# Late cross-attention of a two-layer decoder: another order of turns, maxima products, scores and value products

## The diff under test

The turn of a step's maxima goes from unit 3 to unit 1 of the next step (`TURN` is 1), after the scores of that unit; `turn_unit` gives the new places in the ring. The block of value products and the keep stay at unit 3 (`TOGETHER`). Ahead of the block, unit 3 now has its maxima product, two scores units instead of one, and the maxima products of units 4 and 5. Unit 4 has nothing left, and unit 5 one scores unit. ScalarE follows the same order. The number of products, exponentials and reductions is what it was, and so are the buffers and banks.

```diff
--- before.py
+++ after.py
@@ -43,7 +43,8 @@
 
 
 STEP = 2 * NKB
-TURN = 3
+TURN = 1
+TOGETHER = 3
 LAG = 10
 SLOTS_RING = 3
 LAST = STEPS - 1
@@ -54,7 +55,19 @@
 
 def turn_unit(i):
 
-    return (STEP + 1) * i if i < LAST else LAST_TURN + LAST + 1
+    return (STEP + 1) * i - 2 if i else 0
+
+
+def units_at(g):
+
+    u = g % STEP
+    return (g - LAG, g - LAG + 1) if u == TOGETHER else () if u == TOGETHER + 1 else (g - LAG,)
+
+
+def maxima_at(g):
+
+    u = g % STEP
+    return (g, g + 1, g + 2) if u == TOGETHER else () if u > TOGETHER else (g,)
 
 
 def score_unit(k):
@@ -1090,21 +1103,23 @@
             warm(6)
             for g in range(STEP * STEPS + LAG):
                 i, u = g // STEP, g % STEP
+                ahead = maxima_at(g) if i < STEPS else ()
                 if i < STEPS:
                     if g == LAG - 1:
 
                         pe.wait_ge(m["qlo"], 4)
                     if 1 <= g < 14:
                         warm(1, RING[2] if g < LAG else PV_BANK)
-                    if g < LAG or u != TURN + 2:
-                        maxima(g)
-                    if g >= LAG and u == TURN + 1:
-                        maxima(g + 1)
-                if g >= LAG:
-                    scores(g - LAG)
+                for at in ahead[0:1]:
+                    maxima(at)
+                for k in units_at(g):
+                    if 0 <= k < STEP * STEPS:
+                        scores(k)
+                for at in ahead[1:]:
+                    maxima(at)
                 if u == TURN and 1 <= i < STEPS:
                     turn_maxima(i - 1)
-                if u == TURN and 2 <= i < STEPS:
+                if u == TOGETHER and 2 <= i < STEPS:
                     block(i)
 
                 k = g - LAG
@@ -1198,11 +1213,12 @@
 
             for g in range(STEP * STEPS + LAG):
                 i, u = g // STEP, g % STEP
-                if g >= LAG:
-                    exps(g - LAG)
+                for k in units_at(g):
+                    if 0 <= k < STEP * STEPS:
+                        exps(k)
                 if u == TURN and 1 <= i < STEPS:
                     place_maxima(i - 1)
-                if u == TURN and 2 <= i < STEPS:
+                if u == TOGETHER and 2 <= i < STEPS:
                     keep(i)
                 if g - LAG == LAST_TURN:
                     place_maxima(LAST)
```

## The computation

```python
def _L1_xattn_ref(q, k, v, W_q, b_q, W_k, b_k, W_v, b_v, W_o, b_o):   # k = v = ctx_1024 [16,1500,128]
    D_K = 8                                                           # 16 heads
    qh = _split_heads(q @ W_q.T + b_q, bs)                            # [16,16,56,8]
    kh = _split_heads(k @ W_k.T + b_k, bs)                            # [16,16,1500,8]
    vh = _split_heads(v @ W_v.T + b_v, bs)
    scores = jnp.einsum('bhqd,bhkd->bhqk', qh, kh) / jnp.sqrt(jnp.float32(D_K))
    weight = jax.nn.softmax(scores, axis=-1)
    attn = jnp.einsum('bhqk,bhkd->bhqd', weight, vh)
    return attn.transpose(0, 2, 1, 3).reshape(bs, -1, 128) @ W_o.T + b_o

x = x + _L0_attn_ref(...); x = x + _L0_xattn_ref(...); x = x + _L0_ffn_ref(...)
x = x + _L1_attn_ref(...)
x = x + _L1_xattn_ref(_layernorm(x), ctx_1024, ctx_1024, ...)
x = x + _L1_ffn_ref(_layernorm(x), ...)
```

## Baseline

| | before |
|---|---|
| median of 3 runs | 207.73 us (207.7 to 208.07) |
| profiled execution, time | 207.17 us |
| its span, slowest core | 205.1 us (cores 204.4 to 205.1) |
| granted clock | 1.000 on all 8 cores |
| PE busy, 156 to 162 us | 6.00 of 6.00 us |
| DVE busy, 156 to 162 us | 4.69 us |
| ACT busy, 156 to 162 us | 4.07 us |

### One profiled run, no edit

One profiled execution on the slowest core, in us unless ns is written; L12 is line 12 of the kernel. 1 busy time (PEld: TensorE's weight loads), 2 busy tenths in 40 slices (PEclk: granted clock), 3 DMA queues, 4 the chain that ended last, 5 costly groups with the idle time before them and its releaser, 6 DMA issues.

```text
span 204.7 us, 4703 instructions; the slowest of 8 cores (204.4 to 205.1 us)
## 1 busy us (share of the span) xinstructions
PE 194.9 (95%) x1851; PEld 165.4 (81%) x1851; DVE 136.1 (67%) x360; ACT 126.7 (62%) x271; POOL 45.9 (22%) x52
## 2 busy tenths in 40 slices
PE   7989999899999999999998999999899999999995
PEld 7677978788899888889985675788788888778994
DVE  3563699876699787858735645667988888325322
ACT  5078667757276566564737749581377776775960
POOL 1039499991000000000020073102910000000000
PEclk9999999999999999999999999999999999999999
DMA  4999953100598060400000039999994000000000
GB/s 88 295 295 237 276 202 132 70 0 4 203 355 306 8 39 4 56 5 3 0 11 0 3 74 214 224 218 200 352 295 157 3 3 0 3 3 5 0 0 13
DMA packets 5782, 22.29 MB, mean 109 GB/s; under 512 B 1702, under 2 KB 2438, under 8 KB 4480
## 3 DMA queue, kind: packets, MB, share of 16 engines
q1 hardware_dynamic: 5328, 21.79, 39.0%
q10 hardware_dynamic: 432, 0.20, 0.5%
HBM read 17.22 MB, written 0.06 MB: 84 GB/s over the span
## 4 chain that ended last, share of the span: by engine, by line
PE 85%; DVE 11%; issue 1%; ACT 1%; ACTq 0%
PE PS L636 8%; PE PS L326 6%; PE PS L1021 6%; PE PS L659 5%; PE PS L1062 5%; PE PS L1050 5%; PE PS L661 5%; PE PS L660 5%; PE PS L615 4%; PE PS L616 4%; PE PS L617 4%; PE PS L1473 4%; PE PS L1464 4%; DVE ctxT L1228 3%; PE PS L942 2%; DVE plain L845 2%
## 5 line engine op out<-in xcount | busy, mean ns | idle before, releaser
L776 ACT ACTIVATE HL<-PS 125x512 fp32r<-125x512 f32 (+1 forms) x48 | 25.2, 542 | 26.2 <-PE PS L636 26.2
L861 DVE TENSOR_TENSOR HL<-PS,HL 125x512 fp32r<-125x512 f32 (+1 forms) x48 | 29.5, 623 | 9.0 <-ACT HL L776 7.5
L845 DVE CUSTOM_DVE_ANT_0 plain<-PS,plain,consts 128x500 f32<-128x500 f32 x42 | 30.3, 734 | 6.1 <-PE PS L617 5.9
L1228 DVE TENSOR_REDUCE ctxT<-PS 112x2 f32<-112x1000 f32 x24 | 27.9, 1194 | 4.9 <-PE PS L1021 4.8
L636 PEld LDWEIGHTS PS<-consts,plain 128*125 128x125 f32 x159 | 24.4, 186 | 2.5
L1197 ACT ACTIVATE plain<-PS 125x448 f32<-125x448 f32 x48 | 22.6, 547 | 5.3 <-PE PS L1050 5.0
L636 PE MATMUL PS<-consts,plain 128*125 128x128 f32 x159 | 25.1, 272 | 0.0
L787 ACT ACTIVATE plain<-plain,sums 128x1500 f32<-128x1500 f32 x14 | 21.7, 1547 | 4.2 <-DVE sums L853 4.2
L326 PE MATMUL PS<-ones 128*128 128x128 f32 x120 | 20.2, 302 | 1.1 <-DVE eps L1665 1.1
L659 PE MATMUL PS<-HL 125*128 125x512 f32 (+1 forms) x48 | 20.2, 421 | 0.8 <-DVE HL L861 0.6
L326 PEld LDWEIGHTS PS<-ones 128*128 128x128 f32 x120 | 18.3, 214 | 2.7 <-issue 1.1
(11 more groups left out here) (227 smaller groups left out, 361.7 us busy)
## 6 DMA issues: line engine op xcount, KB each, us to landing
weights_area<-in_experts SPq DMA_DIRECT2D x8, 1024.0 KB, 13.0
HL<-HL SPq DMA_DIRECT2D x20, 187.5 KB, 4.1
ctxT<-in_ctx_T SPq DMA_DIRECT2D x2, 750.0 KB, 17.5
plain<-in_bias SPq DMA_DIRECT2D x2, 750.0 KB, 18.4
weights_area<-in_ctx_V SPq DMA_DIRECT2D x2, 750.0 KB
weights_area<-in_fold SPq DMA_DIRECT2D x1, 1024.0 KB, 8.3
vo_w<-in_vo SPq DMA_DIRECT2D x1, 1024.0 KB, 27.0
HL<-plain SPq DMA_DIRECT2D x4, 187.5 KB, 3.9
```

The lines of the kernel that those rows point to most:

```text
L776: nc.scalar.activation(pH[k % 3][:, 0:width(g)], PS[0:KC, 2 + k % 3, 0:width(g)], ACT.Copy)\
L845: nc.vector.tensor_tensor_reduce(prob[s][:, j * KB:(j + 1) * KB], PS[:, SCORE_BANKS[at % len(SCORE_BANKS)], 0:KB], bias_tile[s // GA][j], ...
L861: nc.vector.tensor_tensor(pL[k % 3][:, 0:width(g)], PS[0:KC, 2 + k % 3, 0:width(g)], pH[k % 3][:, 0:width(g)].bitcast(fp32), ALU.subtract) ...
L1228: nc.vector.tensor_reduce(late_part[i % 2].rearrange("p s w -> p (s w)")[:, at:at + 2], PS[0:2 * S, bank:bank + 2, 0:KB], AX, ALU.max).the ...
```

## Forecast, written ahead of the run

The prediction took TensorE's chain, with its wait for VectorE after each block, to bound the late attention; gains of 1.1, 0.3 and 0.1 us summed to 1.5 us, hence 206.2 us, range 205.6 to 207.4 us.

## On the chip

Run time stayed within half a per cent, up by 0.46%.

| | before | after |
|---|---|---|
| median, 13 runs each | 207.73 us | 208.77 us |
| ratio after to before | | 1.0046, 95% interval 1.0024 to 1.0069 |
| profiled execution's slowest core | 205.1 us (core 1) | 207.2 us (core 7) |
| core 1 in it | 205.1 us | 205.7 us |
| layer norm copy to layer norm copy around the late attention, core 1 | 49.66 us | 50.59 us |

The account below looks back on a forecast made before the run.

Parts of the forecast that it names:

- gains of 1.1, 0.1 and 0.3 us: Late attention: 1.1 us from five periods between six blocks, 0.1 us at the start, 0.3 us at the last turn.
- VectorE was late with the last pair: After each block the third maxima product waits 0.22 us for VectorE, whose last pair's products stand behind the 1.29 us block.
- The strongest way to the other side: Placing queues behind two exponentials; second scores unit waits 0.3 us in six steps, start 0.5 us: 208.5 us; slower 0.06.
- the margin of ScalarE: In each step the placing, behind an exponential of about 0.46 us, is done some 0.2 us before the scores needing it.
- The period of 4.33 us: Block to block in the late attention without the 0.22 us wait; VectorE's about 4.0 us a step still fits.
- its 0.31 us wait: At the end, the turn of the last maxima waits 0.31 us for VectorE; this wait goes, gaining 0.3 us.

## Looking back

### Why the prediction was wrong

The forecast was 206.2 us, faster; the kernel takes 208.77 us against 207.73 us.

**The main cause.** The change takes TensorE's wait for VectorE out of each later step (0.22 us: a maxima product falls from 0.45 to 0.23 us in the chain), and puts an equal wait for ScalarE in its place (two scores units ahead of the block take 0.64 in place of 0.43 us). Block follows block after 4.58 us, against 4.56 us. So the five periods give nothing, and what the new order costs at its edges is left: 0.62 us at the start and 0.21 us at the end. The forecast had gains of 1.1, 0.1 and 0.3 us in these three places. With the 0.10 us of the periods this is the 0.93 us by which the late attention grew, from 49.66 to 50.59 us. That it is ScalarE was shown by leaving out half of each exponential: the changed kernel's period fell to 4.40 us, the period of the kernel before stayed at 4.55 us.

**What was right.** VectorE was late with the last pair because its products stood behind the 1.29 us block, and it keeps up in the new order. With half of each reduction left out, the kernel before lost this wait too. The strongest way to the other side, that the second scores unit waits for ScalarE, was named, with 0.3 us a step and 0.5 us at the start; measured were 0.2 and 0.6 us. It was thought unlikely (0.06 for slower).

**The step that failed.** It is the margin of ScalarE. The prediction had the placing "1.2 us of TensorE work before the scores that need it, behind an exponential of about 0.46 us", done 0.2 us ahead, and took that for enough. The placing was done 0.17 us ahead (at 168.46 us, where the second scores unit had its slot at 168.63 us), and the unit still came 0.21 us late. The trace shows why: the placing has to be through before the weights of that product are loaded, and not before the product. The load started at 168.57 us, 0.11 us behind the end of the placing, while in a bundle without a wait it starts 0.27 us ahead of its product. Together this is 0.38 us that are needed, an estimate from the traces. It holds in a second one: with half of each exponential left out the placing was done 0.33 us ahead, and the pair of scores units lost 0.06 us. That a product can't start at once when its load is late was not isolated by a run of its own. That the 0.2 us came out nearly right was in part luck: from the end of the turn to the slot there is 0.93 us of TensorE work and not 1.2, and the exponential that was running and the placing took 0.76 us of it; 1.2 us less 0.46 us and a placing of 0.34 us would have been 0.4 us.

The Trainium skill (ScalarE: Activation LUTs, What ACT_TABLE_LOAD costs) puts an operation with immediate operands at 186 ns and 0.833 ns for each element, with some 93 ns of overlap in a row. By that, 448 columns are 0.56 us alone and 0.47 us in a row, an estimate. The trace is close to it: 0.54 us alone, and 0.44 us from start to start in a row (three take 1.43 us). The Trainium skill also says (TensorE: Matmul & The Clock Gate, Architectural detail) that TensorE can pull weight loads ahead of matmuls that are still running. The trace agrees: the second scores unit's load starts at 168.57 us, while the first one's products run from 168.25 to 168.63 us.

**Why no other order got there.** Before, the two maxima products behind the block need no bank that ScalarE holds, and gave it 0.64 us for the keep. With them ahead of the block, scores come at once when the block ends, while ScalarE has stood idle for 0.96 us of it. With only the pair of maxima products ahead of the block and the turn in its old place, the turn waited for ScalarE and the pair for VectorE (4.59 us, 1.0024 of the time before). With the second scores unit put back, the turn and the scores behind it waited (4.59 us). With the turn a unit sooner, from the fourth step on, the placing ended 0.45 us sooner, and the third exponential's bank held TensorE instead (4.70 us). The period of 4.33 us that the prediction took as TensorE's own was reached by none of them; the best was 4.40 us, with half of each exponential left out.

**The start.** The prediction counted 0.1 us of gain here; 0.62 us were lost. About half of it comes with the pair: with only the last pair moved ahead of the block the start lost 0.31 us, since the pair waits for VectorE there and the first block stands behind it (the pair takes 0.72 us in place of 0.45 us). The rest comes with the turns. Two were moved ahead to a place where the last pair's reduction and split are not through, since no block runs between: the first turn waited 1.12 us, where the kernel before has no wait. With the reductions halved the start was still 0.87 us behind its twin (0.44 us of it the first turn's wait, 0.25 us the scores' wait for ScalarE ahead of the first block). With the first three steps in the old order the start was as before, and the first early turn after them cost 0.51 us. So it is the changeover to the new order that costs, at either place tried; an order of the first steps that avoids it was not tried.

**The end.** The turn of the last maxima did lose its 0.31 us wait, but the scores behind it wait for ScalarE, and 0.21 us were lost where 0.3 us were to be gained. With half of each exponential left out, and with the second scores unit back behind the block, this loss is gone, but the gain of 0.3 us did not come in either (0.02 and 0.00 us against the order before); what takes its place there was not looked into.

### What to carry to other kernels

A wait that ends last can be only the first of several that are nearly as late: the kernel before had 0.22 us of wait for VectorE, and with it out of the way by shorter reductions the turn already waited 0.10 us for ScalarE. Before a block of work is moved across others, each engine's queue is added up from the end of the block to the operation that the moved work needs, and the margin is counted to the load of the product's weights and not to the product: 0.17 us was 0.2 us too little here. And work that stands between a request and its answer is filler: whoever moves it, or moves the answer's use ahead of it, pays the wait at the edges of the loop, where no filler has come yet.

### What was not expected

- The step into the block depends on what runs ahead of it: TensorE's weight loads idle 0.36 us ahead of it behind a maxima product and 0.20 us behind a turn. Out of the block, the first product of 500 or 224 columns takes 0.19 us more in the chain than its like, in all orders (0.64 in place of 0.45 us for two maxima products, 0.41 in place of 0.22 us for a scores unit).
- In the kernel before with half reductions, three cores (1, 5 and 7) stopped for 0.83 to 1.11 us in the middle of the third block, each behind the 29th of its 48 products, with nothing in the profile that they waited for; the other five have no such stop. What it is stays open. It hides a part of the gain: the spans of the three are 203.5 to 203.8 us and those of the others 202.3 to 202.5 us, against 204.4 to 205.1 us with full reductions, and the one execution in which no core was longer than 202.4 us took 204.99 us, where the median is 206.56 us.
- On the chip of the first four runs (those that moved the pair, the second scores unit, the first steps and the turn) the granted clock averaged 0.94 in the first 50 us of core 1 and 1.00 in the late attention, and the kernel before took 208.89 us there against 207.73 us. The ratios are taken on the same chip.
